# Quantised feed-forward: where VectorE measures the hidden tile

### What does this kernel compute?

```python
def _weight_quant(w):
    scale = 1.0 / jnp.clip(jnp.mean(jnp.abs(w)), 1e-05)
    return jnp.clip(jnp.round(w * scale), -1.0, 1.0) / scale
def _act_quant(x):
    scale = 127.0 / jnp.clip(jnp.max(jnp.abs(x), axis=-1, keepdims=True), 1e-05)
    return jnp.clip(jnp.round(x * scale), -128.0, 127.0) / scale
def _bitlinear(x, w):
    return jnp.einsum('bsi,oi->bso', _act_quant(x), _weight_quant(w))
gate = jax.nn.silu(_bitlinear(x, w_gate))         # 256 -> 1024
up = _bitlinear(x, w_up)                          # 256 -> 1024
x = _layernorm(x + _bitlinear(gate * up, w_down)) # 1024 -> 256
```

### Which lines change?

VectorE's order within a tile is changed. Before: at odd tiles the maximum and inverse of a later state, then the product of tile n, the row (and at odd tiles the moments) of tile n - 2, then the maximum and inverse of tile n. After: the product of tile n, at once its maximum and inverse, then the measurement of the later state, then the row and moments of tile n - 2. `out_scale` gets four columns instead of two, as that of tile n is now written before that of tile n - 2 is read. No other engine's program is changed.

```diff
-        h_max, h_scale, h_inv, out_scale = (sb(n, [P, 2]) for n in ("h_max", "h_scale", "h_inv", "out_scale"))
+        h_max, h_scale, h_inv = (sb(n, [P, 2]) for n in ("h_max", "h_scale", "h_inv"))
+        out_scale = sb("out_scale", [P, 4])
...
-                def measure_hidden(t):
+                def measure_hidden(n, t):
...
-                    nc.vector.tensor_scalar(out_scale[:, one], h_scale[:, one], w_scale[:, 2:3], None, ALU.mult)
+                    nc.vector.tensor_scalar(out_scale[:, n % 4:n % 4 + 1], h_scale[:, one], w_scale[:, 2:3], None, ALU.mult)
...
-                    nc.vector.scalar_tensor_tensor(core.rows[:, TT * e + t, :], ps[:, Y_BANK, 0:D], out_scale[:, t:t + 1],
+                    nc.vector.scalar_tensor_tensor(core.rows[:, TT * e + t, :], ps[:, Y_BANK, 0:D], out_scale[:, n % 4:n % 4 + 1],
                                                    tile_of(core, i, t), ALU.mult, ALU.add).then_inc(row_added, 1)
...
                 for n in range(TILES):
                     i, t = divmod(n, TT)
+                    hidden_product(n, i % 2, t)
+                    measure_hidden(n, t)
                     if t == 1 and i + 2 < B:
                         dve.wait_ge(in_scaled, i + 1)
                         measure_state(i + 2, i % 2)
-                    hidden_product(n, i % 2, t)
                     if n >= 2:
                         finish_row(n - 2)
-                    measure_hidden(t)
```

### What does the profiler show before the change?

One profiled execution on the slowest core, in us unless ns is written; L12 is line 12 of the kernel. 1 busy time (PEld: TensorE's weight loads), 2 busy tenths in 40 slices (PEclk: granted clock), 3 DMA queues, 4 the chain that ended last, 5 costly groups with the idle time before them and its releaser, 6 DMA issues. The chain is left out here.

```text
span 2010.3 us, 33273 instructions
## 1 busy us (share of the span) xinstructions
PE 1772.8 (88%) x12380; PEld 1468.2 (73%) x12380; DVE 1167.0 (58%) x2378; ACT 935.6 (47%) x1748; POOL 451.6 (22%) x731
## 2 busy tenths in 40 slices
PE   2699999985999999758867969979999999999997
PEld 1577777765788887625547969967888888888886
DVE  2466667743676767468865868954254353443533
ACT  1267777651555555555545746654132331332311
POOL 3533344101111110024433855510000000000000
PEclk9699999985999999969987989989999999999999
DMA  5765566606776777090000013340000000000000
GB/s 168 160 142 128 126 135 136 129 5 158 175 164 154 169 158 155 5 311 11 0 0 1 2 61 114 119 157 15 1 32 32 1 32 11 22 32 1 21 11 22
DMA packets 106877, 164.61 MB, mean 82 GB/s; under 512 B 13376, under 2 KB 85056, under 8 KB 102720
## 3 DMA queue, kind: packets, MB, share of 16 engines
q1 hardware_dynamic: 101600, 158.34, 31.1%
q10 hardware_dynamic: 5120, 4.20, 1.2%
HBM read 115.83 MB, written 54.00 MB: 84 GB/s over the span
## 5 line engine op out<-in xcount | busy, mean ns | idle before, releaser
L2143 ACT ACTIVATE ffn_hidden_slots<-ps,ffn_sh 128x512 f32<-128x512 f32 x128 | 88.1, 688 | 424.2 <-PE ps L2029 424.2
L2029 PE MATMUL ps<-ffn_uT_hi,h 128*128 128x512 f32 x512 | 200.2, 391 | 2.3 <-DVE ffn_uT_lo L2186 2.3
L2029 PE MATMUL ps<-ffn_gT_hi,ffn_h 128*128 128x512 f32 x512 | 199.7, 390 | 2.0 <-DVE ffn_gT_lo L2199 2.0
L2029 PE MATMUL ps<-ffn_gT_lo,ffn_h 128*128 128x512 f32 x512 | 199.8, 390 | 0.0
L2029 PE MATMUL ps<-ffn_uT_lo,h 128*128 128x512 f32 x512 | 199.6, 390 | 0.0
L609 ACT ACTIVATE cross_probs<-ps 128x512 f32<-128x512 f32 x192 | 115.4, 602 | 108.2 <-PE ps L419 70.3
L609 ACT ACTIVATE latent_probs<-ps 128x512 f32<-128x512 f32 x192 | 115.4, 602 | 99.2 <-PE ps L419 56.1
L824 DVE TENSOR_REDUCE latent_neg_max<-ps 128x2 f32<-128x512 f32 (+1 forms) x192 | 129.8, 682 | 40.4 <-PE ps L398 28.6
L148 POOL TENSOR_TENSOR shifted<-moments,eps 128x4 f32<-128x4 f32 x8 | 1.6, 202 | 659.5 <-DVE moments L2219 659.5
L2197 DVE CAST ffn_hT_hi<-ffn_hidden_slots 128x512 fp32r<-128x512 f32 x64 | 27.3, 427 | 195.4 <-ACT ffn_hidden_slots L2143 195.4
L824 DVE TENSOR_REDUCE cross_neg_max<-ps 128x2 f32<-128x512 f32 (+1 forms) x192 | 129.2, 682 | 9.0 <-PE ps L398 8.5
(11 more groups left out here) (431 smaller groups left out, 5318.7 us busy)
## 6 DMA issues: line engine op xcount, KB each, us to landing
latent_split<-latent_qk_hi SPq DMA_DIRECT2D x16, 512.0 KB, 3.0
latent_split<-latent_qk_lo SPq DMA_DIRECT2D x16, 512.0 KB, 4.2
queries<-latent_split SPq DMA_DIRECT2D x32, 256.0 KB, 4.9
keys<-latent_split SPq DMA_DIRECT2D x32, 256.0 KB, 6.2
cross_split<-cross_qk_hi SPq DMA_DIRECT2D x16, 512.0 KB, 3.1
cross_split<-cross_qk_lo SPq DMA_DIRECT2D x16, 512.0 KB, 4.1
queries<-cross_split SPq DMA_DIRECT2D x32, 256.0 KB, 4.9
keys<-cross_split SPq DMA_DIRECT2D x32, 256.0 KB, 6.5
```

What stands on the lines that cost most here:

```text
L2029: last = nc.tensor.matmul(out_ap, a, b, start=start and n == 0, stop=stop and n == 1, **kw)
L2143: nc.scalar.activation(hidden_slots[:, n % 2], ps[:, HIDDEN_BANK + o % 4, :], ACT.Gelu, scale=scales[:, o:o + 1]).then_inc(activated, 1)
```

### What were the times without the change?

| | |
|---|---|
| median of 3 runs | 2010.58 us (2000.95 to 2011.05) |
| span of the profiled execution | 2010.3 us |
| TensorE matmul / weight load busy | 1772.8 us (88%) / 1468.2 us (73%) |
| VectorE / ScalarE / GpSimd busy | 1167.0 us (58%) / 935.6 us (47%) / 451.6 us (22%) |
| in 940 to 980 us: TensorE / VectorE / ScalarE / GpSimd busy | 32.30 / 33.63 / 21.78 / 19.05 of 40.00 us |
| granted TensorE clock in 950 to 960 and 960 to 970 us | 1.00, 0.83 |

### What was predicted before the run?

The prediction took a ring of waits through GpSimd's program order as the bound: some 13.5 against 10.2 us over about 13 pairs is +43 us, plus some 2 us for the last pairs, giving 2055 us, range 2038 to 2070.

### What happened to the run time?

Change in run time: +3.1%.

The changed kernel takes 2067.86 us (2065.68 to 2073.75, 4 runs) against 2005.76 us (2000.13 to 2011.05, 4 runs) for the kernel before: a ratio of 1.0313, 95% interval 1.0295 to 1.0332, 3.1% slower. The profiled executions span 2067.8 and 2010.3 us.

The account below looks back on a forecast made before the run.

Parts of the forecast that it names:

- the ring: Quantised feed-forward, 880 to 1047 us: the longest chain of waits also runs through GpSimd, which works in program order.
- an earlier inverse: Odd hidden tile: moments on VectorE release its rounding on GpSimd, however early its inverse is ready.
- How much the ring grows: VectorE behind the odd product: maximum, scales, inverse and state's measurement precede row and moments, adding 3.2 to 3.3 us.
- The measurement: VectorE measuring the later state, now behind the odd product and ahead of row and moments: 1.60 us.
- The length of a pair: Odd product to odd product: 5.34 + 3.2 + 4.4 = 12.9 us at full clock, 14.3 at low; 10.2 before.
- the mean: Average pair of tiles after the change: some 13.5 us against 10.2 before, over about 13 pairs.
- The full-clock figure: Pair at TensorE's full clock: 12.9 us, with 4.4 us from the odd tile's rounding to the next odd product.
- The low one: Pair at TensorE's low clock: 14.3 us, with 5.80 us from rounding to next odd product in the trace before.
- the 45 us of loss: Feed-forward: +43 us over about 13 pairs, plus some 2 us for last pairs with no state to measure.
- The strongest way to the other side: If GpSimd's order didn't hold the odd tile: VectorE limits, 9.6 us a pair, 9 us less, 2001 us; faster 0.03.

### Why was the prediction right, and where its size was off?

The main cause: the change puts the moments of a batch row about 3 us later on VectorE, and two other engines have work on those moments in front of the next odd tile's work. (The odd tile is the second of the two tiles of a batch row.) GpSimd takes the statistics and rounds a later state before it rounds the odd hidden tile. With the odd tile's rounding moved ahead of them on GpSimd, and nothing else changed, 50 of the 62 us went: 2017.65 us against 2067.86. With ScalarE's normalising moved behind the odd tile's gate as well, the kernel took 1996.2 us, 0.5% less than the kernel before, with VectorE's changed order left as it is.

**What the ring is.** The prediction said that the longest ring of waits (from one odd tile's product on VectorE through the other engines to the next odd tile's product) runs through GpSimd's program order, so that an earlier inverse brings the odd tile nothing. The trace shows it: in the changed kernel, for an odd product that starts at 963.00 us, the inverse is ready at about 966.1 us and the rounding starts at 971.31, behind the moments at 968.55, the statistics and the state's rounding. The Trainium skill, "PSUM — Partial Sum Buffer", section "Engine vs sequencer instructions", says that the queues of ScalarE, VectorE and GpSimd are strictly first in, first out. The trace agrees: GpSimd idled 9.80 us in front of the moments, with the work that others waited for behind that wait.

**How much the ring grows.** The prediction put the odd tile's maximum and inverse (1.71 us) and the measurement of the later state (1.60 us) in front of the moments, 3.2 to 3.3 us in all. Measured: the rounding starts 8.31 us behind its product against 5.34, so 2.97 us more. The measurement was a little too dear, as it took 1.08 us in its new place (966.09 to 967.17 us). With the measurement alone put back ahead of the product the kernel took 2046.0 us, so about a third of the loss was gone.

**The length of a pair.** For the time from one odd product to the next the prediction gave 12.9 us at TensorE's full clock, 14.3 us at the low one (1.2 instead of 2.4 GHz), and took 13.5 us as the mean, against 10.2 before. The full-clock figure holds: with matmuls filling TensorE's wait, so that its granted clock stayed at 1.00, a pair took 12.7 us. The low one was a little small: it took 5.80 us from the rounding to the next product out of the trace before, from a stretch that was slowed only in part, and in the changed kernel this took up to 6.66 us and a pair 14.0 to 15.3 us. But the mean is the term that was mis-sized. In the kernel before, about every second pair was slowed (odd products at 947.44, 957.16, 968.30 and 978.03 us: 9.7 and 11.1 us in turn, granted clock 0.91). In the changed kernel every pair from 890.03 to 1020.75 us takes 14.0 us or more, 14.5 us on average, as TensorE idles some 4 us before each odd tile (granted clock 0.84, the gate product in the slowed bursts up to 1.92 instead of 1.03 us). One us more in each of 13 pairs is what lies between the 45 us of loss that were forecast and the 57.5 us between the profiled executions (2010.3 and 2067.8 us). That 2067.86 us still lies within 2038 to 2070 is partly luck: the loss by the medians was 62 us, but from 2005.76 us for the kernel before and not from the 2010.58 with which the forecast started; from there it would have ended at some 2073.

The clock's price is 25.5 us, measured by keeping TensorE busy: 2042.32 us. What is left is some 36 us (2042.32 against 2006.22 for the kernel before in the same comparison). This is not the whole price of the later order, as the kernel before loses time to the low clock too: six of its pairs were some 1.4 us longer than the others, an estimated 8 us. At full clock on both sides a pair took 12.7 us against 9.7, which is the 2.97 us by which the rounding came later.

The Trainium skill, "TensorE: Matmul & The Clock Gate", section "Loop structure matters more than you think", shows as a bad loop one in which TensorE waits long before every matmul, and says that they then run cold. The trace agrees: transposes took 1.97 us behind 4.06 us of idle time, and 1.09 us behind 1.14 us. The last wait alone did not decide it: in the kernel before they took 1.09 us behind 1.79 us and 1.72 us behind 2.05, and with the measurement alone put back one burst ran at full speed behind 3.58 us.

**The strongest way to the other side.** The prediction said that if GpSimd's order did not hold the odd tile, VectorE's own work of 9.6 us per pair would be the limit and the time 2001 us. That condition was false for this change, but the number is what lies behind it: with both orders mended a pair took 9.45 us and the kernel 1996.2 us. One step was missing from it: GpSimd's order was not the only one. With it mended alone a pair stayed at 10.79 us, because ScalarE waited 4.16 us for the same moments before it normalised, and copied and gated the odd tile behind that. GpSimd's order was still the larger part: 50 us went with it, and some 21 more with ScalarE's.

**The rival that fell.** The changed trace also shows 18.8 us of new waits of TensorE for the row that VectorE now adds later. With the row alone put back directly behind the product those waits went and the kernel still took 2069.5 us; with GpSimd's order mended they grew to 53.4 us and the kernel became 50 us faster. Ending a wait gains nothing where the engine only comes earlier to the next one: with the row put back, TensorE's waits for GpSimd's rounded tile grew from 58.7 to 69.4 us.

### What carries over to other kernels?

Before an operation is moved later on one engine, list who waits for it and what stands behind that wait in the waiting engine's own order: the price is paid where the next tile's work stands behind a wait for the last tile's. A reordering that brings one result forward has to be judged with the order in which the consumers take their results: here the same VectorE order costs 3.1% alone, and the kernel is 0.5% below the kernel before with GpSimd and ScalarE reordered to match. Whether those two reorderings would have gained as much, or more, with VectorE's old order was not run, so no run here shows that the changed order itself is worth having. When a change makes TensorE wait longer before each burst, ask how many of the bursts will run at the low clock. With some 4 us of idle time before each odd tile all pairs from 890 to 1021 us were slowed; with the measurement put back, and waits of 3.3 to 4.1 us, three of the thirteen pairs from 894 to 1064 us took 11.6 us, as TensorE kept the full clock there, and the others 12.6 to 14.3.

### What did the runs show of the hardware?

The small VectorE operation that scales the later state's maximum (128x2) takes 0.17 us alone, and ends with GpSimd's rounding of a hidden tile when it starts during it. In the kernel before it took 0.46 us in each of the 13 batch rows from 894 to 1018 us, in the changed kernel 0.17 us in all 12 from 893 to 1054 us. With the state measured ahead of the product again it took 1.11 us where it started together with GpSimd's rounding, and 0.79 us where it started 0.36 us behind it (1010.16 against 1009.80 us). GpSimd and VectorE over 956 to 958 us of that run:

```profile
956.38 1.12 POOL L1126 TENSOR_SCALAR quant_hidden<-quant_hidden,quant_h_inv 128x1024 f32<-128x1024 f32 x1
956.41 1.11 DVE L1155 TENSOR_SCALAR quant_x_scale<-quant_x_max 128x2 f32<-128x2 f32 x1
```

In the kernel before GpSimd's rounding ran from 955.63 to 956.75 us and the scaling from 956.31 to 956.77: it ended with it. The Trainium skill, "GPSIMD Engine Reference", section "1. Specifications", says that GpSimd's interfaces to SBUF are shared with VectorE, with contention by VectorE instructions in a 2-port perf mode or with two SBUF inputs. These rows agree with such a contention, but no run here isolated it or shows the mode of the instruction. It cost VectorE some 0.3 us per pair in the kernel before and is no part of the loss.
